# First graph layer: the query-spreading matrix from a broadcast row of indices in place of transposed one-hot rows

**Profiler page.** The page is one execution under the profiler, slowest core; times in us unless marked ns, Lnnn a source line. Parts: engine busy times, 40 slices in busy tenths (PEclk is TensorE's granted clock), DMA queues, the critical chain, the costliest instruction groups (busy, mean ns, idle before and its releaser), DMA issues.

```text
span 5431.7 us, 80667 instructions
## 1 busy us (share of the span) xinstructions
PE 3112.2 (57%) x16434; PEld 2593.2 (48%) x16435; DVE 3287.6 (61%) x8410; ACT 1330.8 (24%) x2491; POOL 3583.3 (66%) x3680
## 2 busy tenths in 40 slices
PE   1855556565536244444443699999998444444443
PEld 1544545454535144444443377777776344444443
DVE  6437778877887544444445677777776444444443
ACT  3111112111102100000000266666665222221222
POOL 1377777777730377777775377777777477777775
PEclk9956788777758555555555899999999655555555
DMA  2256666667710222212123366666767322222225
GB/s 52 84 157 176 184 196 186 185 182 193 177 50 27 55 53 52 53 53 53 52 52 39 99 189 186 186 187 186 187 186 159 58 56 56 56 55 56 56 56 42
DMA packets 508829, 593.11 MB, mean 109 GB/s; under 512 B 95172, under 2 KB 391023, under 8 KB 508688
## 3 DMA queue, kind: packets, MB, share of 16 engines
q0 software_dynamic: 145888, 355.31, 26.5%
q1 hardware_dynamic: 362800, 236.32, 15.7%
HBM read 508.05 MB, written 83.23 MB: 109 GB/s over the span
## 4 chain that ended last, share of the span: by engine, by line
POOL 41%; issue 20%; DMA 17%; DVE 10%; PE 6%; ACT 2%; DVEq 2%; SPq 1%; POOLq 0%; ACTq 0%
POOL G L565 41%; DMA G<-tab,SRC 12%; DMA mvd<-G 4%; PE PB L419 3%; DVE ACCR L1161 2%; PE PB L935 1%; PE PB L412 1%; DVE ACCR L1168 1%; DVEq L528 1%; ACT H L968 1%; DVE G L439 1%; PE PSA L775 1%; DMA SCR<-in_ea_t 1%; PE PB L853 1%; DVE ACCR L1607 0%
## 5 line engine op out<-in xcount | busy, mean ns | idle before, releaser
L565 POOL DMA_INDIRECT G<-tab,SRC x3584 | 3451.0, 963 | 1641.5 <-issue 1341.5
L1161 DVE TENSOR_TENSOR ACCR<-ACCR,PSA 128x128 f32 (+2 forms) x3584 | 1143.8, 319 | 1298.2 <-PE PSA L775 1114.9
L775 PE MATMUL PSA<-G,S 128*128 128x128 f32 x3584 | 914.3, 435 | 1265.2 <-DMA G<-tab,SRC 1255.0
L775 PEld LDWEIGHTS PSA<-G,S 128*128 128x128 f32 x3584 | 785.9, 323 | 1363.7 <-DVE ACCR L1161 1061.4
L1144 DVE TENSOR_TENSOR S<-PB,REL 128x512 f32<-128x512 f32 x672 | 461.8, 687 | 40.2 <-PE PSA L775 12.0
L775 PE MATMUL PSA<-FLG,S 128*128 128x256 f32 x1792 | 425.7, 381 | 2.0 <-DVE FLG L1589 2.0
L775 PEld LDWEIGHTS PSA<-FLG,S 128*128 128x128 f32 x1792 | 341.7, 191 | 146.4 <-issue 89.6
L876 PE MATMUL PB<-QTR,ST 128*128 x1792 | 353.1, 358 | 49.5 <-issue 44.6
L775 PE MATMUL PSA<-SCR,S 128*128 128x137 f32 x1792 | 332.1, 342 | 66.2 <-DVE ACCR L1161 66.0
L876 PEld LDWEIGHTS PB<-QTR,ST 128*128 128x128 f32 x1792 | 300.9, 254 | 92.8 <-issue 92.5
L775 PEld LDWEIGHTS PSA<-SCR,S 128*128 128x128 f32 x1792 | 306.2, 248 | 75.4 <-DVE SCR L1511 58.9
(11 more groups left out here) (311 smaller groups left out, 3933.4 us busy)
## 6 DMA issues: line engine op xcount, KB each, us to landing
G<-tab,SRC POOLq DMA_INDIRECT x3584, 2.5
mvd<-G SPq DMA_DIRECT2D x224, 256.0 KB
MV<-mvd SPq DMA_DIRECT2D x224, 256.0 KB
SCR<-in_ea_t SPq DMA_DIRECT2D x896, 64.0 KB
SCR<-reld SPq DMA_DIRECT2D x224, 128.0 KB
tab<-G SPq DMA_DIRECT2D x100, 128.0 KB, 1.7
tab<-H SPq DMA_DIRECT2D x58, 64.0 KB
out_x<-X SPq DMA_DIRECT2D x58, 64.0 KB
```

The source lines that it names most:

```text
L565: nc.gpsimd.indirect_dma_start(out=rows[:, slot, j, :], out_offset=None, in_=table, in_offset=bass.IndirectOffsetOnAxis(ap=SRC[:, k:k + 1] ...
L775: last = nc.tensor.matmul(PSA[:, par, j, 0:width], S[:, slot, j, :], rhs(j), start=True, stop=True)
L1161: v_.tensor_tensor(rows, rows, PSA[:, par, j, 0:width], ALU.add).then_inc(s["rows_added"], 1)
```

**Old kernel.**

- Median of 3 runs: 5438.0 us (5436.82 to 5440.19)
- The profiled execution's own time: 5433.6 us
- Its span in the trace: 5431.7 us
- PE / DVE / ACT / POOL busy: 57% / 61% / 24% / 66%
- First layer's gathers: from about 310 to 1480 us
- From 680 to 950 us: POOL / DVE / PE / ACT busy: 200.1 / 216.2 / 163.3 / 51.1 us of 270
- From 680 to 950 us: DMA share, granted TensorE clock: 0.66, 0.82

**Reference program.**

```python
k = typed_linear(x, ntype, Wk).reshape(N, H, Dh)      # Wq, Wv likewise for q, v
kw = jnp.einsum('ehd,hdo->eho', k[src], rel_att)
a = jnp.einsum('eho,eho->eh', kw, q[dst]) * rel_pri * inv_sqrt_d
m = jnp.einsum('ehd,hdo->eho', v[src], rel_msg)
ae = jnp.exp(a - segment_max(a, dst)[dst])
attn = ae / segment_sum(ae, dst)[dst]
h_agg = segment_sum(m * attn[..., None], dst)
...
# layers 2 to 4: segment_sum(xs[src], dst); gated messages; mean of neighbours
```

**Patch.** In the first layer, DVE no longer makes the one-hot matrix of the score quads, PE no longer transposes it and ACT no longer copies the transpose from PSUM. Instead the indices of the edges' targets within their block, as BF16, are stored once more to DRAM in tile order (`relt`); for each quad SP loads one row of 512 of them, broadcast to all 128 partitions, and ACT computes Square(index - partition) and then Relu(1 - square), which is 1 where they agree and 0 elsewhere. The one-hot matrix of the message quads is still made by DVE, reading its iota from PSUM.

```diff
+        relt = dram("relt", (T, P), BF16)
-        STORES = 16 * (5 + sz.chunk)
+        STORES = 16 * (6 + sz.chunk)
+        RELROW0 = S[:, 0, :, :].rearrange("p j e -> p (j e)").bitcast(BF16).rearrange("p (r e) -> p r e", r=2)
+        FAR0 = S[:, 1, :, :].rearrange("p j e -> p (j e)")
...
 # SP, sp_layer0, at the head of step
+                q, _, _, v = at(i, u, 0)
+                if scores and valid(q):
+                    wait(sp, scored["far_known"], q - 1)
+                    sp.sem_inc(may_go, 1)
+                    sp.dma_start(RELROW0[:, v % 2, :], relt.rearrange("(q r) e -> q (r e)", r=QUAD)[bass.ds(q, 1), :]
+                                 .to_broadcast([P, QUAD * P])).then_inc(row_loaded[v % 2], 16)
 # SP, once
+                sp.dma_start(relt.rearrange("(c p) e -> p c e", p=P), RELB).then_inc(tiles_stored, 16)
...
 # PE step
-                q, slot, turn, v = at(i, u, 0)
-                if scores and valid(q):
-                    pe_turn_onehot(pe, s, ps[0]["onehot_ready"], q, v % 2, 0, 1)
                 q, slot, turn, v = at(i, u, -1)
                 if scores and valid(q):
-                    pe.wait_ge(s["st_copied"], q + 1)
+                    pe.wait_ge(s["st_made"], q + 1)
...
 # ACT step
                 if scores and valid(q):
-                    act_copy_onehot(act, s, q, v % 2, s["q_spread"], 0)
+                    act.wait_ge(row_loaded[v % 2], (at(i, u, 0, 2)[2] + 1) * 16)
+                    wait(act, s["st_made"], q)
+                    nc.scalar.activation(FAR0, RELROW0[:, v % 2, :], ACT.Square, bias=minus_p).then_inc(s["far_known"], 1)
+                    wait(act, s["q_spread"], q - 1)
+                    act.wait_ge(s["far_known"], q + 1)
+                    nc.scalar.activation(ST[:, v % 2, :, :].rearrange("p j e -> p (j e)"), FAR0, ACT.Relu, bias=1.0, scale=-1.0
+                                         ).then_inc(s["st_made"], 1)
...
 # DVE
-                return v_.tensor_tensor(S[:, slot, :, :], bc(iota[:, :] if n < 2 else IOTAP, [P, QUAD, P], 1),
+                return v_.tensor_tensor(S[:, slot, :, :], bc(IOTAP, [P, QUAD, P], 1),
...
             dve_proj(dve, 0)
+            c(v_.tensor_copy(IOTAP, iota[:, :]))
...
             def step(i, u, scores, messages):
-                q, slot, turn, v = at(i, u, 0)
-                if scores and valid(q):
-                    onehot(0, q, v % 2)
```

More of the change, by code:

```diff
@@ L108, in build @@
         ident = sb("ident", [P, P])
-        identb = sb("identb", [P, P], BF16)
         iota = sb("iota", [P, P])
@@ L138, in build @@
         PB = [ctx.enter_context(nc.psum_tensor(f"PB{i}", [P, 512], F32)) for i in range(4)]
-        STP = [PB[3 * r][:, 0:256].bitcast(BF16).rearrange("p (j e) -> p j e", j=QUAD) for r in range(2)]
         QD = [PB[1 + r][:, :].rearrange("p (j d) -> p j d", j=QUAD) for r in range(2)]
@@ L483, in build @@
         ps = [edge_sems(n) for n in names]
-        scored = {k: sem(k + "_scores") for k in ("st_turned", "st_copied", "q_spread", "multiplied", "reduced", "grp_turned", "grp_copied")}
+        scored = {k: sem(k + "_scores") for k in ("far_known", "st_made", "q_spread", "multiplied", "reduced", "grp_turned", "grp_copied")}
+        row_loaded = [sem(f"row_loaded{r}_scores") for r in range(2)]
         mv_stored = [sem(f"mv_stored{r}") for r in range(RING)]
@@ L755, in _ @@
             sp.wait_ge(out_stored, 16 * (TURNS_ALL + 1))
[L758 to L767, removed]
         def pe_agg(pe, n, q, slot, par, rhs, width):
@@ L943, in _ @@
             pe_plain(pe, 4)
[L946 to L949, removed]
         @block.scalar
@@ L1136, in onehot @@
             def onehot(n, q, slot):
-                if n == 0:
-                    wait(dve, scored["st_turned"], q - 1)
-                elif n == 1:
+                if n == 1:
                     wait(dve, ps[1]["agg_done"], q - 1)
@@ L1235, in _ @@
             c(v_.tensor_scalar(thr_half, thr, -0.5, None, ALU.add))
-            c(v_.tensor_copy(identb[:, :], ident[:, :]))
             c(v_.memset(ones, 1.0))
```

**Estimate beforehand.** POOL's gathers were taken to pace the first layer, with DVE bounding it only at the hooks. Late rows +17, relief -4 and start, first hook and last quads +3 gave +16 us: 5453 us, range 5436 to 5475.

**Effect.** Run time went up by 1.1%.

The changed kernel takes 5499.6 us (median of 6 runs, 5496.3 to 5504.8) against 5440.1 us of the kernel before measured beside it: ratio 1.0111, interval 1.0098 to 1.0124, or 60 us slower. The prediction was 5453 us with a range to 5475: the direction holds, the size does not. The spans of the two profiles differ by 54.0 us (5431.7 and 5485.7), and it is all in the first layer: POOL's last gather of that layer ends at 1531.1 us instead of 1476.1. Its first gather starts at 243.8 us and did so at 243.7 before, not at about 310 as the table ahead of the prediction has it.

What follows compares the result with a forecast made beforehand.

Steps and rivals of the forecast that it cites:

- The pace: First layer between hooks: POOL issues 16 gathers in 20 us, 5.0 us a quad; DVE bounds only at hooks.
- The price of a hook before the change: First layer, around a hook: POOL issues 9 and 14 gathers instead of 16 each, 9 lost or 11 us.
- The chain: First layer: SP's row follows quad s-1's gathers and store, ACT works 0.71 + 0.63 us, then puts probabilities DVE needs.
- DVE ends its step 2 to 5 us later: Behind the gathers; pace unchanged, but five hooks with messages lose 2 to 5 us each, 10 to 25 us.
- Traffic: First layer's added row loads: no term in the sum; only the faster case mentions a little contention less.
- The relief: One one-hot less ahead of the first multiplication after each of six hooks, 4 us less; between hooks only idle time.
- the prediction's sum: Whole kernel: +17 - 4 + 3 = +16 us, with most doubt in how late the rows land.
- the start: Extra store ahead of the first layer, with the first hook and the last quads: 3 us more.
- The other side: Rows land within about 2 us, nothing waits, 4 us saved at hooks: 5433 us; faster by over 0.2%: chance 0.08.

**Why the prediction was too low.**

**The main cause: the row of indices arrives too late, and three engines put unrelated work behind it.** Asking for the same row one quad earlier, with all loads and all engine work unchanged, took the kernel from 1.0111 times the time before to 0.9997 (0.9988 to 1.0007), about 62 us less, and two quads earlier to 0.9974.

- **The pace, right.** The prediction said that POOL's gathers set the pace of the first layer, 5.0 us for a quad (four tiles of 128 edges), and that DVE holds it up only at the six hooks among them, the places where it forms the segment maxima of a part, is away for 25 us, and the ring of four quads runs full. In the profile after, the last gather of the layer ends 55.0 us later, and 48 of these 55 us are lost around the hooks: 141 us over the pace instead of 93. The price of a hook before the change, put at 11 us, was 10.8 us for the first and 15.5 to 17.6 us for the others; the forecast did not use it.
- **The chain, its start right and its end wrong.** The prediction said that SP asks for a row only when the previous quad has landed, right behind a store that took 4.6 us. In one step SP asked at 744.28 us and ACT started on the row at 748.92, 4.6 us later. It then said that DVE would be held by the probabilities that ACT puts behind the matrix. DVE waited for those only 3.0 us from 680 to 950 us, and 13.8 us in the whole first layer. They stand ahead of the row's wait within a step, so only the row of the step before holds them up. DVE was held by PE, which waits for the late matrix.
- **The failed step: "DVE ends its step 2 to 5 us later".** DVE's multiplication started 2.8 us after its quad's last gather before the change and 12.5 us after it since, 9.7 us later (quads 86 to 99); in the stretch without messages (quads 10 to 35) it was 2.1 and 8.4 us. The five hooks with messages lost 6.5 to 11.2 us more each, not 2 to 5, together 43 us where the forecast had 17, and the first hook another 5.4. That the lag leaves the pace alone and is paid at the hooks was right; its size was not.
- **What the estimate left out.** It followed the code of ACT and took no account of what PE has behind its wait. PE sums the weighted messages behind the spreading that needs the late matrix, and DVE's step begins with the adds of that sum: from 680 to 950 us DVE waited 80.5 us there instead of 1.7. Once in four steps ACT also copies a group of exponentials behind the row, and PE waited 154 us in all for that copy. With only that copy put ahead of the wait for the row the kernel took 1.0057 times the time before, half of the loss.
- **Traffic, booked as nothing.** The same rows loaded into memory that nothing reads made the kernel before 0.43% slower, 23 us. The DMA share from 680 to 950 us rose from 0.66 to 0.73, there and in the changed kernel.
- **The relief, booked too low.** The prediction gave the removed DVE and PE work 4 us. With only two rows loaded, once, so that every matrix is made from one of them, the kernel took 0.9958 times the time before, 23 us less; an unread one-hot put back on DVE, in the kernel with the rows one quad ahead, cost 10 us (2 to 17 by the intervals). Of the 23 us, 9 were at the hooks, 7.5 in the five stretches between them and about 6 behind the last gather. The prediction had said that DVE's and PE's relief gives nothing between hooks.
- **The sum as measured.** From the kernel before: 23 us less with the change and no row loads, 9 more with rows two quads ahead (the intervals of these two overlap), 12 more with rows one quad ahead, 62 more with rows at their place in the changed kernel. Lateness costs about 62 us or more of this, where the prediction's sum had 20 us for it and for the start. The two terms booked too low, relief and traffic, pull in opposite directions, so that their errors largely cancel in the total. That is luck and no merit of the estimate.
- **The other side.** The strongest way to a faster kernel was said to be rows that nothing waits for, with 5433 us. With rows asked for two quads ahead the multiplication came only 1 us later than before the change, and the kernel took 5420.8 us against 5434.2 us of the kernel before measured beside it, 13 us less where the prediction had 5. The condition was right and its gain too small.

The Trainium skill, in "DMA: Bandwidth & Descriptors", section "Anatomy of one DMA — SWDGE (gpsimd) path", puts a fixed cost of about 2 us on a DMA issued from GpSimd and says that most of it is the confirmation that the last byte has landed; for 128 KB its fit gives an estimate of 2.3 us. The rows of indices are issued by SP and not by GpSimd: the very first, with no gather and no message store ahead of it but a store of the layer's table 0.5 us before, took 3.3 us from issue to use (241.68 to 245.01), and one among the gathers and stores took 4.6 us (744.28 to 748.92). The measurement decides, and among the gathers it is about twice the estimate.

What stays open: how much of the 23 us of relief is PE's transposes, ACT's copy or the iota read from PSUM (a one-hot took 0.68 us with either source from 680 to 780 us, so the iota does not show in its own time). Open is also by what path unread rows slow the layer: their bytes, or their place ahead of the message load in SP's code. With the rows two quads ahead the kernel was only about 9 us slower than without row loads (0.9974 against 0.9958), so 23 us is the price of the rows in the kernel before alone.

**What to carry to other kernels.**

When a value that was made on the chip is replaced by one that is loaded, ask for it so early that it lands before its first reader comes up, and count from the event that lets the issuing engine go on: here one quad of 5 us earlier was worth about 60 us. Before pricing a late input, list for every engine what stands behind its wait in program order, and follow those into the other engines: here one unrelated copy behind the wait made half of the loss. In this kernel a lag that left the steady pace alone was still paid wherever a buffer had to cover a stall, once per stall, and what counted was the lag with which the stall was entered: 11.8 us at the third hook with late rows, 5.4 with the rows one quad ahead, 2.9 before, and that hook lost 28.4, 18.8 and 17.2 us.

**What the runs showed that was not expected.**

- Row loads that nothing reads, 128 KB a quad against 1 MB of gathers, stores and loads there already, cost 0.43%; the gathers of the first 36 quads took 182.9 us instead of 180.7, and the rest is mostly at the hooks (107 us lost instead of 93).
- A longer wait of ACT did not mean a later kernel: ACT waited 125.0 us for rows from 680 to 950 us in the changed kernel (1.0111), and 151.5 us with the staging copy moved (1.0057).
- The granted TensorE clock of that window was 0.82 before and 0.72 after, with PE busy for 163 and 143 us. It was 0.76 without row loads, the fastest kernel, and 0.73 with the rows two quads ahead, faster than before too, so the fall of the clock does not explain the time.
